# Cross-attention block: another order for the first loads, weight splits and PSUM copies, and 28 identity transposes ahead of the first turn

**Profile.** One profiled execution on the slowest core, in us unless ns is written; L12 is line 12 of the kernel. 1 busy time (PEld: TensorE's weight loads), 2 busy tenths in 40 slices (PEclk: granted clock), 3 DMA queues, 4 the chain that ended last, 5 costly groups with the idle time before them and its releaser, 6 DMA issues.

```text
span 713.4 us, 29958 instructions
## 1 busy us (share of the span) xinstructions
PE 672.8 (94%) x12192; PEld 622.7 (87%) x12192; DVE 405.2 (57%) x942; ACT 502.7 (70%) x996; POOL 461.3 (65%) x540
## 2 busy tenths in 40 slices
PE   2789999999999999999989999999999999699997
PEld 1778998999999999899989999999999998699996
DVE  3455555555555555656555555555555555478884
ACT  2577777777777777787776777777777777477675
POOL 3376666666666666666666666666666666858782
PEclk9999999999999999999999999999999999999999
DMA  8424111110000111111111111111111101000011
GB/s 207 136 70 98 31 32 33 29 28 20 23 24 24 28 29 31 31 38 38 38 37 37 35 36 35 35 35 35 35 35 35 29 21 29 15 2 27 25 29 38
DMA packets 25624, 28.47 MB, mean 40 GB/s; under 512 B 7520, under 2 KB 15712, under 8 KB 25568
## 3 DMA queue, kind: packets, MB, share of 16 engines
q1 hardware_dynamic: 25568, 27.67, 15.9%
HBM read 8.79 MB, written 2.10 MB: 15 GB/s over the span
## 4 chain that ended last, share of the span: by engine, by line
PE 49%; DVE 17%; ACT 12%; issue 11%; POOL 7%; DVEq 1%; DMA 1%; POOLq 0%; SPq 0%; ACTq 0%
PE ring L836 11%; POOL fold L379 7%; PE ring L920 7%; PE ps_m L940 6%; DVE mx L658 6%; PE ring L854 5%; PE ring L907 4%; ACT kT L475 4%; DVE P L662 4%; PE ring L1012 4%; PE ps_s L884 3%; ACT qT L475 3%; DVE ol L674 3%; PE ps_s L1000 3%; PE ring L1000 3%
## 5 line engine op out<-in xcount | busy, mean ns | idle before, releaser
L379 POOL TENSOR_TENSOR fold<-P 128x512 f32<-128x512 f32 x64 | 82.7, 1292 | 182.0 <-ACT P L488 178.8
L667 DVE TENSOR_REDUCE sm<-fold 128x16 f32<-128x128 f32 x64 | 18.3, 286 | 205.5 <-POOL fold L379 205.5
L488 ACT ACTIVATE P<-P 128x512 f32<-128x512 f32 x128 | 80.9, 632 | 61.1 <-DVE P L662 61.0
L389 POOL TENSOR_TENSOR P<-P,rs 128x1024 f32<-128x1024 f32 x64 | 121.9, 1905 | 0.7 <-DVE rs L669 0.7
L504 ACT ACTIVATE oh<-ring 128x512 fp32r<-128x512 f32 x128 | 69.5, 595 | 72.2 <-PE ring L920 71.9
L674 DVE TENSOR_TENSOR ol<-ring,oh 128x512 fp32r<-128x512 f32 x128 | 80.5, 671 | 51.5 <-ACT oh L504 51.5
L662 DVE TENSOR_TENSOR P<-ps_s,mx 128x512 f32<-128x512 f32 x128 | 88.5, 692 | 6.4
L658 DVE TENSOR_REDUCE mx<-ps_s 128x8 f32<-128x512 f32 x128 | 87.5, 683 | 2.8 <-PE ps_s L884 1.7
L379 POOL TENSOR_TENSOR fold<-fold 128x256 f32<-128x256 f32 (+1 forms) x128 | 76.4, 597 | 10.0
L907 PE MATMUL ring<-ident,P 128*128 128x128 f32 x512 | 74.6, 279 | 6.2 <-ACT kT L475 3.3
L475 ACT ACTIVATE qT<-ring 128x512 f32<-128x512 f32 x128 | 72.4, 592 | 8.4 <-PE ring L836 6.7
(11 more groups left out here) (193 smaller groups left out, 2086.5 us busy)
## 6 DMA issues: line engine op xcount, KB each, us to landing
vy<-vx SPq DMA_DIRECT2D x64, 256.0 KB, 3.8
out<-xs SPq DMA_DIRECT2D x16, 128.0 KB, 1.8
cx<-in_ctx SPq DMA_DIRECT2D x16, 96.0 KB, 3.2
raw_q<-in_L_xattn_Wq SPq DMA_DIRECT2D x2, 512.0 KB, 5.7
raw_o<-in_L_xattn_Wo SPq DMA_DIRECT2D x8, 128.0 KB, 7.3
raw_k<-in_L_xattn_Wk SPq DMA_DIRECT2D x1, 512.0 KB, 5.2
raw_v<-in_L_xattn_Wv SPq DMA_DIRECT2D x1, 512.0 KB, 7.1
wp_raw<-in_L_xattn_Wp SPq DMA_DIRECT2D x1, 512.0 KB, 9.0
```

The source lines that it names most:

```text
L379: pool.tensor_tensor(fold[i][:, :, :], src[:, :, 0:n], src[:, :, n:2 * n], ALU.add).then_inc(fold_done, 1)
L389: pool.tensor_tensor(v, v, rs[:, p, :].unsqueeze(2).broadcast_to([128, H, N]), ALU.mult).then_inc(p_norm, 1)
L488: act.activation(v, v, ACT.Exp, scale=SCALE).then_inc(exp_done, 1)
```

**Starting point.**

| what | before |
|---|---|
| median of 3 runs | 713.54 us (713.25 to 714.9) |
| profiled execution | 715.17 us, span 713.4 us |
| PE busy over the span | 672.8 us, 94% |
| ACT, POOL, DVE busy | 502.7, 461.3, 405.2 us |
| first matmul product starts | 14.66 us |
| PE busy from 10 to 60 us | 39.4 of 50 us |
| PE busy from 60 to 100 us | 39.9 of 40 us |
| granted clock, 15 to 20 us | 1.00 |
| granted clock, 37 to 40 us | 0.50 |

**Reference program.**

```python
def _attn(xq, xc, Wq, Wk, Wv, Wo, bo):
    q = (xq @ Wq).reshape(B, N, HEADS, D_HEAD)
    k = (xc @ Wk).reshape(B, S, HEADS, D_HEAD)
    v = (xc @ Wv).reshape(B, S, HEADS, D_HEAD)
    attn = softmax(einsum('bnhd,bshd->bhns', q, k) * scale)
    out = einsum('bhns,bshd->bnhd', attn, v).reshape(B, N, HEADS * D_HEAD)
    return out @ Wo + bo
x = _attn(_ln(x, g1, b1), _ln(x, g1, b1), Wq1, Wk1, Wv1, Wo1, bo1) + x
x = _attn(_ln(x, g2, b2), context, Wq2, Wk2, Wv2, Wo2, bo2) + x
x = _geglu_ff(_ln(x, g3, b3), Wp, bp, Wf, bf) + x
```

**Change tried.** The loads: the first norm's gain and offset come right after the first x, and the second x before Wv. ScalarE copies the first turned activations before it splits Wk, takes value copies and Q copies of group 1 between the exps, and splits Wo in step 0. VectorE splits Wq and takes the rest of the first activations before it waits for the second x; the maxima of the second half come ahead of the sums of the first half, and the sums of the second half and the split of Wo move into step 0. TensorE transposes the identity 28 times into a PSUM bank, once the identity is made and before the first turn.

```diff
@@ -270,11 +270,11 @@
                 sp.dma_start(bet[:, n, :], b.partition_broadcast(128)).then_inc(done, 16)
 
             load_x(0)
+            load_norm(0, g1, b1, g_in)
             load_w(0, 0, Wq1)
             load_w(0, 1, Wk1)
-            load_norm(0, g1, b1, g_in)
+            load_x(1)
             load_w(0, 2, Wv1)
-            load_x(1)
             load_x(2)
             load_w(0, 3, Wo1)
             load_norm(1, g2, b2, c_in)
@@ -521,6 +521,8 @@
                     v_copies(J + 1, 1 - par, (1, 2))
                     exp(J + 1, 0, 1)
                     v_copies(J + 1, 1 - par, (3,))
+                if isinstance(J, int) and J == 0:
+                    split_weight(0, 3)
                 if isinstance(J, int) and J in W2_STEPS:
                     split_weight(1, W2_STEPS.index(J))
                 if known(J) > 0:
@@ -540,20 +542,22 @@
                     qk_copies(J + 2, 1)
 
             split_weight(0, 0)
+            xt_half(0, 0, 0)
             split_weight(0, 1)
-            xt_half(0, 0, 0)
             qk_copies(0, 0)
             split_weight(0, 2)
             qk_copies(0, 1)
             xt_half(1, 1, 0)
+            v_copies(0, 0, (0,))
             exp(0, 0, 0)
-            v_copies(0, 0, (0,))
+            v_copies(0, 0, (1, 2))
             exp(0, 0, 1)
-            v_copies(0, 0, (1, 2, 3))
-            split_weight(0, 3)
+            v_copies(0, 0, (3,))
+            qk_copies(1, 0, (0,))
             exp(0, 1, 0)
+            qk_copies(1, 0, (1, 2))
             exp(0, 1, 1)
-            qk_copies(1, 0)
+            qk_copies(1, 0, (3,))
             qk_copies(1, 1)
             act.wait_ge(c_in, 128)
 
@@ -693,6 +697,9 @@
                 if more:
                     maxes(J + 1, 0, 0, (1,))
                 norm_aggregate(J + 3)
+                if isinstance(J, int) and J == 0:
+                    sums(0, 1)
+                    split_weight(0, 3)
                 if more:
                     sums(J + 1, 0)
                 av_rest(J, 0)
@@ -713,19 +720,17 @@
 
             norm_first(0)
             norm_apply(0, 0, True)
+            split_weight(0, 0)
+            xt_rest(0, 0, 0, ps_m)
             norm_first(1)
-            split_weight(0, 0)
             split_weight(0, 1)
-            xt_rest(0, 0, 0, ps_m)
             norm_apply(1, 0)
-            norm_first(2)
             split_weight(0, 2)
             xt_rest(1, 1, 0, ps_m)
             maxes(0, 0)
+            norm_first(2)
+            maxes(0, 1)
             sums(0, 0)
-            maxes(0, 1)
-            split_weight(0, 3)
-            sums(0, 1)
             dve.wait_ge(x_in[3], 16)
             steps(dve, step)
             av_rest(FFK - 1, 1)
@@ -1036,7 +1041,13 @@
                 if down:
                     down_products(f - 1, 1 - par)
 
+            def busy(n):
+
+                for _ in range(n):
+                    pe.transpose(ring[0][:, 0:128], ident[:, :], ident[:, :])
+
             pe.wait_ge(id_done, 2)
+            busy(28)
             turn(0, 0, 0)
             projections(0, 0, 0, 0, True)
             projections(0, 0, 0, 1, True)
```

**Predicted.** TensorE was taken as busy without a break from 60 us, so only the prologue counted: 4.4 + 1.5 + 2.7 + 2 - 2 = 8.6 us, from 713.5 to about 705 us; predicted 705.0 us, range 701.5 to 709.0.

**Effect.** The edit hardly moved the run time (-0.46%).

| what | before | after |
|---|---|---|
| median of 14 runs each | 714.46 us (712.79 to 716.85) | 711.94 us (709.36 to 714.03) |
| ratio after / before | | 0.9954, 95% interval 0.9942 to 0.9966 |
| profiled execution | 715.17 us, span 713.4 | 711.19 us, span 709.4 |
| first matmul product starts | 14.66 us | 10.21 us |
| turn of group 3 (second transposes of step 1) | 59.83 us | 53.51 us |

The kernel is faster by 0.46%: 3.3 us by the ratio, 2.4 to 4.1 us by its interval (the two medians in the table lie 2.5 us apart). The forecast was 8.6 us. The two turns (transposes of a group's normed activations by TensorE) and the spans in the table show where the profiled pair stands: 6.3 us ahead at the turn of group 3, 5.1 us at the last turn, 4.0 us at the end.

The account below looks back on a forecast made before the run.

Parts of the forecast that it names:

- The start: Prologue: with the norm's loads first, the first product starts near 10.2 us instead of 14.66, 4.4 us off.
- The pace of the first products: First 24 products, 223 ns each: if the 28 transposes leave TensorE at its faster pace, up to 2 us, counted 1.5.
- its opposite case: Prologue and step 0: transposes delay the turn, TensorE falls to 0.50, moved work holds step 0; near 716 us, slower 0.03.
- The middle: Around the second half's maxima and group 1's Q copies: reordering takes 2.7 us, plus up to 2 us from slow products.
- what is given back: POOL's serial folds and normalisations: second-half sums now behind the next group's maxima lose about 2 us of the middle's gain.
- From 60 us on nothing changes, so the gain of the prologue is the gain of the kernel: Loop: TensorE busy without a break from 60 us, loop unchanged, so the change is worth what the prologue loses.

Follow-up runs that it names:

- the start alone: Only the new order of first loads and splits plus the 28 transposes, against the kernel before; later order and Wo split as before: 710.51 us, ratio 0.9937.

**Why the prediction was wrong: the prologue gained 6.3 us of the 8.6, and half of that was lost behind it.**

The prediction was 705.0 us, by a sum of 8.6 us. Measured were 3.3 us (ratio 0.9954). The direction was right. The main cause of the gain is the new order of the first loads and splits: with that and the transposes alone the kernel took 710.51 us, ratio 0.9937, while the new order of the exps, maxima and sums alone measured 715.26 us, ratio 1.000. The main cause of what is missing is that TensorE's lead of 6.3 us at 53.5 us (where it turns the activations of group 3, in step 1) shrinks to 4.0 us by the end of the profiled span. Of the 5.3 us that are missing, 2.3 were missing at 53.5 us already, 2.3 went between there and the end of the span, and 0.7 lies between the profiled pair and the timed ratio.

- **The start: forecast 4.4 us, measured 4.45.** Right. The first product moved from 14.66 to 10.21 us. The reading was sound: VectorE, which runs its program in order, stood 5.60 us for the second x, and the split of Wq and the rest of the first activations, which didn't need it, stood behind that wait. (A second profile of the kernel before has 15.39 us, so the mark itself moves by 0.7 us from run to run.)

- **The pace of the first products: forecast 1.5 us, measured 0.7.** The prediction let the 28 transposes leave TensorE at its faster pace for the first 24 products of the projections. These took 4.64 us instead of 5.35. The transposes ended at 7.5 us, TensorE was busy for 0.28 us between 8 and 10 us, and the granted clock then was 0.61 and 0.54 (mostly the 1.2 GHz level) in the next two stretches of 2 us. With 12 more transposes in that idle place the 24 products took 3.11 us at a granted clock of 1.00. So the idea was right, and the 28 transposes alone don't secure it: of the three profiles that leave the place idle, two have the fall (4.64 and 4.59 us), and one, with the new order of loads and splits alone, hasn't (3.00 us). The prediction named the fall only in its opposite case. Taking the 28 transposes out altogether left the time where it was: 711.40 us against 711.94. (The faster pace was read as 105 ns per product, from 19 counted in 2 us; from start to start they are 118 ns apart.)

- **The middle: forecast 2.7 us net, measured 1.2 in the whole change and nothing alone.** This is the new order of copies, maxima and sums around the first softmax. Its gain was put at 4.7 us and was 3.8 by the first softmax turn (TensorE's transposes of the first softmax); what is given back on POOL's serial chain of folds and normalisations was put at 2 us and was 2.6. Of these, 1.9 are lost up to POOL's fold for the next group (8.6 us after that turn instead of 6.7): VectorE now meets the sums of the second half behind the next group's maxima, so POOL's second normalisation starts 6.7 us after the first softmax turn (38.18 against 31.49) where it had started 1.5 us after it (41.96 against 40.42). The other 0.7 us are lost in that group of folds. The Wo split, moved to the same place, runs beside POOL's fold; both are slow there, 3.11 us for two halves where the Wq split takes 1.29, and 1.71 us for a fold that takes 1.27 alone. The split was slow before as well, 2.87 us beside POOL's normalisation, but POOL then stood idle for 3.3 us ahead of its next fold, so nothing was lost by it. No run moved the split alone. Timelines of VectorE and POOL after, and POOL's second normalisation before:

```profile
8.53 1.29 DVE L622 TENSOR_TENSOR W0ql<-raw_q,W0qh 128x512 fp32r<-128x512 f32 x2 [3.03 <-ACT W0qh L460]
...
39.18 3.11 DVE L622 TENSOR_TENSOR W0ol<-raw_o,W0oh 128x512 fp32r<-128x512 f32 x2 [1.09 <-ACT W0oh L460]
```

```profile
40.03 1.71 POOL L379 TENSOR_TENSOR fold<-P 128x512 f32<-128x512 f32 x1
```

```profile
41.96 1.91 POOL L389 TENSOR_TENSOR P<-P,rs 128x1024 f32<-128x1024 f32 x1 [0.69 <-DVE rs L669]
```

  The Trainium skill, "SBUF — State Buffer", section "SBUF: two separate sides", says that VectorE operations with two SBUF inputs and GpSimd operations that read SBUF contend for one port pair; the slow split and the slow fold agree with it. Alone, the middle lost the rest of its gain to TensorE's clock in its profile: the clock fell to 0.50 in step 0, and from the first softmax turn to the turn of group 3 that run took 22.96 us instead of the 22.02 of the whole change, which has no fall there.

- **"From 60 us on nothing changes, so the gain of the prologue is the gain of the kernel": the step that failed most.** Of the 6.3 us at the turn of group 3, the profiled pair loses 1.2 in the loop and 1.1 ahead of the feed-forward. The second is the clock: at the same place in the program, where TensorE waits for the last groups, the kernel before has one short fall to 0.50 and the changed one a fall of about twice the length, and the part from there to the end took 98.7 us instead of 97.6. With 34 more transposes in the idle places there the clock stayed at 1.00 and that part took 96.1 us. (The new orders as such don't bring the longer fall: with them and without the 28 transposes it was as short as before, and that part took 97.5 us.) As to the first, the loop's 1.2 us, what grew there are waits that the profile puts under "issue" (it shows nothing that TensorE waits for), 3.7 us instead of 2.4. In three profiles the loop is the shorter, the fewer of them there are: 557.2 us between the two turns in the changed kernel, 556.0 before, and 554.1 with more transposes in the prologue, where they are 0.7 us. The change without its transposes fits less well, with 3.9 us of them in 556.4; so that they cost the 1.2 us is likely and not shown.

- **And the profile is a mild case.** The changed kernel's median granted clock over 14 timed runs is 0.990, its profile's 0.993; that of the kernel before over 54 runs, timed beside the experiments, is 0.995. A run of 710 us with a mean of 0.990 has spent 710 x 0.010 x 2 = 14 us at the lower level, one with 0.995 7 us. About half of this difference is a matter of counting, if the timed runs are like the profile: in the changed kernel the slow first products stand in the mean, with 3.4 us (0.61 and 0.54 over two stretches of 2 us), while the equally slow ones of the kernel before stand at 1.00. The rest goes with the change: the kernel before, run again, kept 0.995, and the new order of the exps, maxima and sums alone, without any transposes, had 0.9925. More transposes in two idle places of the prologue brought the median clock to 0.994, those ahead of the feed-forward to 0.996, so it is not added work that lowers it; the two profiles have the clock at 1.00 behind these places, where the changed kernel's had fallen. The Trainium skill, "TensorE: Matmul & The Clock Gate", section "What's actually happening", says that the lower clock is the default and that activity releases it; the trace agrees as far as the fall at 10 us and the one at 612 us both come right behind stretches in which TensorE was busy for 0.28 and 0.44 of 2 us. Not every such stretch brings a fall at 10 us, as the 3.00 us above show.

- **What stays open.** Only one timed run of the changed kernel is profiled, so where its other runs have their further falls is not shown. Step 0 is the likely place: without the transposes, and with the middle order alone, the profile has a fall there, after a wait of 2.7 us for VectorE. And what sets the "issue" waits of the loop wasn't tried. The two profiles of the kernel before have the same 2.4 us of them, other programs with the same loop 0.7 to 4.0 us, so they go with the program and not with the run. The traces point to the loading of instructions: in the eight profiles TensorE has 27 stalls of over 0.25 us between 60 and 600 us, and each starts 0.6 to 2.2 us after a packet of 16 KB on the profile's DMA queue q8, kind "instruction"; from 130 to 270 us the changed kernel has no such packet and no such stall. Most of these packets bring none. That this is the cause is not shown. The faster time with the prologue's idle places filled (ratio 0.9913) owes part of itself to fewer of these waits, and is not a clean price of the clock.

**What to carry to other kernels.**

Work that a load or another engine releases late belongs behind all work that could run without it; here that one rule about an in-order engine's program was worth nearly the whole gain. Time taken off a prologue is not yet time taken off the kernel: mark one event behind the prologue and one near the end in both profiles, and look whether the lead is still there. If TensorE is to be kept at its faster clock by filler work, fill the idle place right ahead of the work that matters, and look at the granted clock of many runs, since one profile can be a lucky one. Compare mean clocks only where both programs have the same stretches counted.

**What the runs showed that was not expected.**

- The first products of the kernel before run at 223 ns each on average, the slow pace, in stretches whose granted clock the profile gives as 1.00 (15 to 20 us). From about 19.7 us they are 118 ns apart. At the start of these programs the spacing of the matmuls tells the pace, and the column doesn't.
- The 28 transposes brought the faster pace at different points: their spacing fell from 213 to 110 ns at 7.0 us in the profile of the whole change, at 5.1 us in that of the start alone. In the first the 24 products behind them still took 4.64 us, in the second, with the same transposes, 3.00 us.
- The Trainium skill, "TensorE: Matmul & The Clock Gate", section "Part 4: PE-mode transpose", says that transposes in TensorE's transpose mode don't bring on the full clock. Here float32 transposes of an identity, which the profile lists as MATMUL, brought it on and held it: nothing else ran on TensorE when their spacing fell from 213 to 110 ns, with them in the idle place the next 24 products took 3.11 us, and the fall ahead of the feed-forward was gone. Whether they run in the mode that the page means the profile doesn't say; for them the measurement decides.
